# Layers of a graph network: the first half column of adjacency in three pieces, and another place for the sort keys' load

## The diff under test

The first half column of layers 1, 2, 4 and 5 is loaded by three transfers, of 3, 4 and 6 source tiles, into the same slot, each with a semaphore of its own, and TensorE waits for each just ahead of the matmuls that read it. A run of a piece in DRAM is 384, 512 or 768 bytes long, where the whole half column has runs of 1664 bytes. In layer 1 the keys' load is issued behind the second half column instead of ahead of the first. Layer 3 keeps its loads.

```diff
--- before.py
+++ after.py
@@ -1141,6 +1141,8 @@
         if put_in_order:
             lists_in, ordered, read_back, placed = sem("lists_in"), sem("ordered"), sem("read_back"), sem("placed")
         arrived = [sem(f"arrived{i}") for i in range(slots)]
+        pieces = () if both_ways else ((0, 3), (3, 7), (7, HW))
+        early = [sem(f"early{i}") for i in range(len(pieces) - 1)]
         half_done, sums_copied, w_done, acc_done = sem("half_done"), sem("sums_copied"), sem("w_done"), sem("acc_done")
         h_done, turned, h_copied, based, base_added = (sem(n) for n in ("h_done", "turned", "h_copied", "based", "base_added"))
         vec, var_done, dev_done, scaled = (sem(n) for n in ("vec", "var_done", "dev_done", "scaled"))
@@ -1253,10 +1255,6 @@
         with programs(nc) as block:
             @block.sync
             def _(sync):
-                if rank:
-                    sync.dma_start(key_all[:, :], m["key_row"].rearrange("t p -> (t p)").unsqueeze(0).broadcast_to([P, T * P])) \
-                        .then_inc(keys_in, 16)
-
                 def body(i, last):
                     for seq, b, g, r in products(i, last):
                         n, _ = size(g)
@@ -1276,9 +1274,16 @@
                                 wait_apart(sync, half_done, here - slots + 1)
                             a0, a1 = HALVES[k % 2]
                             of = stream.rearrange("(b p) c -> p b c", p=P)
+                            if pieces and isinstance(here, int) and here == 0:
+                                for (t0, t1), landed in zip(pieces, early + [arrived[0]]):
+                                    sync.dma_start(slot[0][:, 0:n, t0 * NB:t1 * NB], of[:, 0:n, t0 * NB:t1 * NB]).then_inc(landed, 16)
+                                continue
                             sync.dma_start(slot[hb % slots][:, 0:n, 0:(a1 - a0) * NB],
                                            of[:, bass.ds(g * GB, n), (r * T + a0) * NB:(r * T + a1) * NB]) \
                                 .then_inc(arrived[hb % slots], 16)
+                            if rank and isinstance(here, int) and here == 1:
+                                sync.dma_start(key_all[:, :], m["key_row"].rearrange("t p -> (t p)").unsqueeze(0)
+                                               .broadcast_to([P, T * P])).then_inc(keys_in, 16)
                 bodies(sync, body)
 
             @block.tensor
@@ -1309,11 +1314,16 @@
                     wait(pe, sums_copied, seq - BACK[b] + 1)
                     for k in range(halves):
                         hb = b * halves + k
-                        if not both_ways:
+                        by_piece = pieces and isinstance(i, int) and i == 0 and hb == 0
+                        if not both_ways and not by_piece:
                             pe.wait_ge(arrived[hb % slots],
                                        i * (spb * halves // slots * 16) + (hb // slots + 1) * 16)
                         a0, a1 = HALVES[k % 2]
                         for a in range(a0, a1):
+                            if by_piece:
+                                for (t0, _), landed in zip(pieces, early + [arrived[0]]):
+                                    if a == t0:
+                                        pe.wait_ge(landed, 16)
                             if both_ways and (a - a0) % 2 == 0:
                                 at = [x[:2] for x in pairs].index((k, a))
                                 if g < GROUPS - 1:
```

## What the kernel has to compute

```python
def _rgcn_conv(h, src, dst, edge_types, W, root, bias):       # three times
    seg = dst * R + edge_types
    sums = segment_sum(h[src], seg, N_NODES * R).reshape(N_NODES, R, -1)
    cnt = segment_sum(ones, seg, N_NODES * R).reshape(N_NODES, R, 1)
    return einsum('nrd,rde->ne', sums / maximum(cnt, 1.0), W) + h @ root + bias
...
# block 1: sums over both directions of an edge, @ W_neig.T + h @ W_self.T + biases
...
def _sage_conv(x, src, dst, W_l, b_l, W_r, num_nodes):        # twice
    mean = segment_sum(x[src], dst) / maximum(deg, 1.0)
    return mean @ W_l + b_l + x @ W_r
...
# block 3: Moebius additions of edge messages, one after the other, per node
```

## Baseline

| what | value |
|---|---|
| median of three runs | 3137.97 us |
| the profiled execution's own time | 3136.14 us |
| its span | 3134.3 us |
| TensorE matmuls busy (PE) | 1667.3 us, 53% |
| VectorE busy | 2018.9 us, 64% |
| first to last matmul of L1323 (layers 1 to 5) | 728.4 to 1866.6 us |
| TensorE's wait at L1323 for half columns from `adj` (layers 1, 2) | 23.1 us, 2 times, longest 13.6 |
| TensorE's wait at L1323 for half columns from `sum_adj` (layers 4, 5) | 18.8 us, 2 times, longest 9.6 |
| half column of 1664 KB from `adj`, issue to landing | 7.3 us median of 60 |

### One profiled run, no edit

How to read it: one execution, slowest core, us unless ns; L and a number is a source line. 1 busy time by engine, 2 the same in 40 slices (tenths; PEclk the granted TensorE clock), 3 DMA queues, 4 the chain that set the end, 5 groups by cost and what they waited for, 6 DMA issues and landing times. The chain is left out here.

```text
span 3134.3 us, 49862 instructions
## 1 busy us (share of the span) xinstructions
PE 1667.3 (53%) x15126; PEld 1122.1 (36%) x15126; DVE 2018.9 (64%) x9315; ACT 846.8 (27%) x1810; POOL 1035.3 (33%) x1090
## 2 busy tenths in 40 slices
PE   1699999997999989999787880000000000000000
PEld 1499999993555545555443440000000000000000
DVE  7799999983444401112452332688888888888885
ACT  1377777760000001001001010222232322222231
POOL 6200000000000050000000056777777777777741
PEclk8799999998999999999887995555555555555555
DMA  4145455458888598884954573222222222222110
GB/s 111 56 196 236 197 211 228 188 225 300 276 272 276 185 307 292 273 272 151 338 177 149 176 238 89 55 55 54 55 54 55 54 55 54 55 54 55 51 36 14
DMA packets 271034, 483.97 MB, mean 154 GB/s; under 512 B 29120, under 2 KB 239934, under 8 KB 264454
## 3 DMA queue, kind: packets, MB, share of 16 engines
q1 hardware_dynamic: 232310, 409.22, 37.2%
q0 software_dynamic: 34624, 70.83, 8.7%
q10 hardware_dynamic: 3920, 2.03, 0.2%
HBM read 354.49 MB, written 127.54 MB: 154 GB/s over the span
## 5 line engine op out<-in xcount | busy, mean ns | idle before, releaser
L1323 PE MATMUL bank<-l_slot,parts 128*128 128x512 f16 (+1 forms) x4550 | 904.7, 357 | 41.9 <-DMA l_slot<-adj 23.1
L1676 POOL DMA_INDIRECT g_ring<-table,g_source x764 | 725.9, 950 | 261.5 <-issue 235.6
L1323 PEld LDWEIGHTS bank<-l_slot,parts 128*128 128x128 f16 x4550 | 400.1, 99 | 487.2 <-DMA l_slot<-adj 23.5
L818 ACT ACTIVATE b_batch<-bank 128x1000 f16<-128x1000 f32 (+1 forms) x400 | 393.6, 989 | 170.7 <-PE bank L857 165.3
L871 PE MATMUL bank<-b_batch,parts 128*128 128x128 f16 (+1 forms) x6250 | 402.5, 218 | 2.0 <-issue 2.0
L871 PEld LDWEIGHTS bank<-b_batch,parts 128*128 128x128 f16 x6250 | 373.0, 98 | 14.4 <-issue 2.1
L1738 ACT ACTIVATE parts<-g_ring,g_c 128x128 f32<-128x128 f32 x764 | 227.4, 386 | 410.5 <-DVE g_c L1896 410.5
L1430 DVE SCALAR_TENSOR_TENSOR l_acc<-bank,rcnt,l_acc 128x128 f32<-128x128 f32 x200 | 56.9, 344 | 425.0 <-PE bank L1334 425.0
L1486 POOL CAST place_i<-place 128x25 int32<-128x25 f32 x1 | 0.2, 205 | 980.2 <-POOLq L84 980.2
L1363 ACT ACTIVATE l_sums<-bank,unscales 128x512 f32<-128x512 f32 (+1 forms) x91 | 57.7, 634 | 948.5 <-PE bank L1323 948.5
L1912 DVE SCALAR_TENSOR_TENSOR bank<-bank,g_ab,parts 128x128 f32<-128x128 f32 x876 | 242.4, 351 | 55.3 <-ACT parts L1738 51.3
(11 more groups left out here) (297 smaller groups left out, 2109.2 us busy)
## 6 DMA issues: line engine op xcount, KB each, us to landing
l_slot<-adj SPq DMA_DIRECT2D x60, 1664.0 KB, 7.3
adj<-b_batch SPq DMA_DIRECT2D x49, 2000.0 KB, 9.7
l_slot<-adj SPq DMA_DIRECT2D x60, 1536.0 KB, 6.7
l_slot<-sum_adj SPq DMA_DIRECT2D x18, 1664.0 KB, 9.4
l_slot<-sum_adj SPq DMA_DIRECT2D x18, 1536.0 KB, 9.5
sum_adj<-b_total SPq DMA_DIRECT2D x49, 400.0 KB, 11.6
g_ring<-table,g_source POOLq DMA_INDIRECT x764, 2.5
l_column<-sum_adj SPq DMA_DIRECT2D x6, 1664.0 KB, 12.1
```

What stands on the lines that cost most here:

```text
L818: act.activation(batch[:, e, 0:n, :, at:at + 4], counts.rearrange("p n (h c) -> p h c n", h=n), ACT.Copy).then_inc(evicted, 1)
L1323: one = pe.matmul(bank, now[:, a, part, :], slot[hb % slots][:, 0:n, (a - a0) * NB:(a - a0 + 1) * NB], start=(k == 0 and a == 0 and part = ...
L1676: pool.indirect_dma_start(l.ring[:, k, t, :], None, table, bass.IndirectOffsetOnAxis(l.source[:, k, t:t + 1], 0)) \
```

## Timing with the edit

The edit hardly moved the run time (-0.25%).

| | before | changed |
|---|---|---|
| median | 3138.52 us | 3130.95 us |
| lowest to highest of 11 runs each | 3135.02 to 3141.26 | 3126.49 to 3133.13 |
| the profiled execution's own time, its span | 3136.14, 3134.3 us | 3132.44, 3130.6 us |

The ratio is 0.9975, 95% interval 0.9965 to 0.9984: 7.6 us by the medians. The two profiled executions lie only 3.7 us apart, since that of the changed kernel lies in the upper part of its eleven times and that of before in the lower part.

A forecast was written before the change was run, and what follows sets the result against it. Bound: a layer's first load, TensorE standing still until a whole half column lands. Layers 2, 4 and 5 give 9.3 us, layer 1 gives 3, sum 12, less 1 for issues and semaphores: 3127 us, range 3122 to 3133.

The forecast's parts named there:

- The first piece lands about 4.2 us after its issue, 3.1 us sooner than the half column: Start of layers 2, 4 and 5: 2.9 us fixed plus 1.3 us for 384 KB, giving 3.1 us per layer.
- the second half column was forecast at 11.5 us: Layer start: it lands at about 11.5 us, before the first 26 matmuls end at 12.1, so TensorE need not wait.
- The 348 GB/s for runs of 512 bytes: Rate of layer 3's loads with 512-byte runs, taken as evidence that the pieces' short runs would not be slow.
- Layer 2 gives as much as layers 4 and 5: Start of layer 2: the same 3.1 us gain as layers 4 and 5 each, 9.3 us for the three.
- the queue's full rate: Loads at the layer starts: a full queue moves 375 GB/s, so 1664 KB take 4.4 us.
- In layer 1 the third half column, behind the keys, limits the gain to 4.3 us, and a wait of 2.9 us may cost the clock, so 3 us are left: Layer 1, second product: third half column lands near 737.2 us; regaining the clock costs up to 2.3 us; 3 us taken.
- the end of the first product was forecast at 734.3 us: Layer 1: the first product would end at 734.3 us, about 6 us earlier than before.
- One us is lost to more issues and semaphores: Whole kernel: 1 us subtracted from the gain for three times the issues and the extra semaphores.
- The strongest way to a slower time, short packets that cost as much as long ones: Pieces take 13.6 us instead of 4.4, about 5 us lost in each of four layers, 3158 us; slower given 0.03.

## Afterwards

### Why the prediction was right, and where it missed

The forecast was 3127 us (3122 to 3133), 11 us less than before; measured were 3130.95 us, 7.6 us less. The direction and the range held. **The main cause of the gain is the shorter wait at the start of layers 4 and 5**, which in the trace became 5.6 us shorter together; layer 1 gave 2.2 us. Adding the pieces of layers 4 and 5, and nothing else, to a kernel that had only the keys' load moved took it from 3132.6 to 3127.7 us. The forecast's excess is layer 2, which gave nothing. The five layers of the profiled execution add up to 4.1 us and not to 7.6: it lay on the slow side of its kernel's times, so its losses are not the typical ones.

- **The first piece lands about 4.2 us after its issue, 3.1 us sooner than the half column: right, and a little too careful.** It was 3.7 to 4.0 us in the four layers, where whole half columns took 7.3 to 7.4. Layers 4 and 5 became 2.9 and 2.7 us shorter for a forecast of 3.1 each. The small difference is the step after it: the second half column was forecast at 11.5 us, as if the pieces moved at the full 375 GB/s, and landed at 12.1 to 12.3, because in layer 4 the second and third piece moved at about 290 to 295 and 319 to 333 GB/s. So TensorE waited 0.2 to 0.75 us. The 348 GB/s for runs of 512 bytes, which the forecast had from layer 3, did not carry over to the piece with such runs; why is open. The Trainium skill, "DMA: Bandwidth & Descriptors", Specifications, gives 512 bytes as the least size for full rate and read-modify-write below it. The trace differs: runs of 512 bytes moved a fifth slower than the 370 GB/s and more of whole half columns, and those of 384 bytes (291 and 326 GB/s) no slower than those of 512.
- **Layer 2 gives as much as layers 4 and 5: wrong, and the step that failed.** The forecast took the queue's full rate for granted. In layer 2 GpSimd scatters the sorted records to DRAM at the same time, and about ten us into the layer the loads fell to 165 GB/s over 2 us. The kernel before had the same stretch (155 GB/s), but TensorE was then still in its first half column. With the pieces it is done with that by then, waited 3.54 us, fell to the lower clock, and had its second product (one aggregation of 50 matmuls is a product) 1.55 us later than before. With the pieces alone, the keys left ahead, it came 0.2 us later. With the scatter held back until two products were done, and nothing else changed, the loads kept 374 to 378 GB/s there and the second product came 3.5 us earlier than before. That kernel took 3124.3 us, 11.7 us less than before. With the scatter held back and pieces in layers 4 and 5 alone the second product of layer 2 came only 0.4 us earlier than before, yet the kernel took 3124.3 us as well. So the cause is shown at the start of layer 2; by the time of the whole kernel it is not told apart from what the late scatter does elsewhere.
- **In layer 1 the third half column, behind the keys, limits the gain to 4.3 us, and a wait of 2.9 us may cost the clock, so 3 us are left: right in the mechanism, smaller in size.** It landed 20.5 us after the first issue and was waited for 2.97 us. The clock fell, 50 matmuls took 12.65 us instead of 10.96, and layer 1 became 2.2 us shorter. In the kernel with the scatter held back, whose layer 1 is the same, the clock did not fall, and layer 1 became 4.0 us shorter. What the forecast did not say is that the pieces have no part in that gain. With whole half columns and the keys moved, layer 1 became 3.8 to 4.8 us shorter in three traces: TensorE starts later, meets the same third half column without a stop, and keeps its clock. With the keys left ahead and the pieces alone, it became 2.5 us shorter. A slip without effect: the end of the first product was forecast at 734.3 us and "about 6 us earlier"; it came at 734.6, which is 7 us earlier.
- **One us is lost to more issues and semaphores: not seen.** Behind the starts the products of layer 2 kept the pace of the kernel before within 0.02 us up to the last three. The 1.7 us that layer 2 lost at its end were not in the forecast; they came with a lower clock, in both traces with pieces in layer 2 and the scatter in its place.
- **As the kernel stands, pieces pay in layers 4 and 5 only.** With the keys moved and pieces in those two layers alone the kernel took 3127.7 us, 8.2 us less than before, while the whole change gave 7.6. The intervals overlap, so this shows that the pieces of layers 1 and 2 bring nothing that can be measured, not that they cost 0.6 us.
- **The length of such a wait did not settle whether the clock falls.** Two kernels with the same layer 1 waited the same 2.97 us there; in one the granted clock was 0.50 behind the wait and 50 matmuls took 12.65 us, in the other it was 1.00 and they took 10.96. The first had also stood still for 0.73 us between the halves of its first product, the second had not; whether that mattered was not tested. The Trainium skill, "TensorE: Matmul & The Clock Gate", What's actually happening, says that the monitor behind the gate runs freely and isn't aligned to the kernel, which fits. The clock may also have a part in the spread of 6.6 us among the runs of the changed kernel; that was not tested.
- **The strongest way to a slower time, short packets that cost as much as long ones, did not occur.** The 768 KB piece, the last, landed 6.7 to 6.9 us after its issue, and its runs of 768 bytes moved at 319 to 333 GB/s, not at half the rate of a whole half column.

### What to carry to other kernels

Splitting a first load gains what TensorE can run ahead of the second; before splitting, set the landing of the second and third loads against the time at which they would now be wanted. If a later load sets the pace, an earlier start only moves the wait, and may add a change of clock. A transfer whose data is wanted late belongs behind the ones that TensorE waits for. Where the start of a stage waits for its loads, small scattered transfers of another engine are better issued once the loads are ahead; here that moved the start of layer 2 by 3.5 us together with the pieces and by 0.4 us without them.

### What the runs showed of the hardware

- GpSimd's scatter, 25 indirect transfers of 16-byte records, moves hardly any bytes, yet while it ran the loads of adjacency fell from about 375 GB/s to 155 (kernel before) and 165 GB/s (changed) over 2 us, first some ten us after the scatter's start and again later (170 GB/s over 2 us in the kernel before, 16 us into the layer). With it held back, the whole half columns in the first 26 us of the layer came at 371 GB/s or more in every 2 us, and the low stretch (182 and 146 GB/s) followed some ten us behind the scatter's new start. Why a scatter does that was not looked into.
- The pieces with runs of 384, 512 and 768 bytes moved at about 291 to 326, 290 to 295 and 319 to 333 GB/s in layer 4, whole half columns with runs of 1536 and 1664 bytes at about 375. Runs of 512 bytes came at 348 GB/s in layer 3.
- An idle stretch of 2.97 us of TensorE cost 1.7 us of clock in one execution and nothing in another; one of 2.71 us, in a third, cost nothing.
